# Two-layer graph network on one core: the last norms moved into the edge loop, edge features loaded ahead of the indices

## What was changed

A body of the edge loop from the 13th on takes the norms of one node tile (a "beat"): its sums are staged in tick 6, turned in tick 7, their statistics made in tick 8, the deviation in tick 9, scale and norm in the next body, where the second norm's statistics follow; the second norm of one tile shares the square root and the reciprocal with the first norm of the next. Beats 0 to 18 begin in bodies, the last tile is done behind the loop. `sumT1` starts from the turned `x1` and not from zero, so neither `x1` in DRAM nor its addition is needed. The four bases of a quad's windows are read by one call. A group's edge features are issued before its indices and wait for `edge_split` alone. POOL has no part in the norms; each tile is stored by itself, from ACT. The gathers of layer 1 wait for the table alone.

```diff
@@ SyncE: loads of a group
             def load_edges(q, g, i):
                 if not (static(g) and g < 2):
-                    for j in range(GROUP):
-                        sp.wait_ge(row_in[q * GROUP + j], 16 * i)
-                sp.dma_start(src_slot[:, q, :], src[g, :, :]).then_inc(src1_in[q], 16)
-                if not (static(g) and g < 2):
                     sp.wait_ge(edge_split, 2 * (g - 1))
                 for half in range(2):
                     sp.dma_start(edge_f[half * DE:(half + 1) * DE, q, :],
                                  edge_T[:, bass.ds(g * GE, GE)]).then_inc(edge_in[q], 16)
+                if not (static(g) and g < 2):
+                    for j in range(GROUP):
+                        sp.wait_ge(row_in[q * GROUP + j], 16 * i)
+                sp.dma_start(src_slot[:, q, :], src[g, :, :]).then_inc(src1_in[q], 16)
@@ ScalarE: layer 0
-                act.activation(sumT1[:, c, :], zero[:, 0:1].to_broadcast([P, NPAD]), ACT.Copy).then_inc(sums_zero, 1)
+                act.activation(sumT1[:, c, N:NPAD], zero[:, 0:1].to_broadcast([P, NPAD - N]), ACT.Copy).then_inc(sums_zero, 1)
...
-                act.dma_start(x1_dram[nodes(n), :], x1_s[0:T, :]).then_inc(x1_out, 16)
...
+                act.wait_ge(x1T_ready, n + 1)
+                act.activation(sumT1[:, :, nodes(n)], x1T[:, :, :], ACT.Copy).then_inc(sum1_begun, 1)
@@ ScalarE: one node tile per body
+            def stage_sums(beat):
+                if not (static(beat) and beat == 0):
+                    act.wait_ge(sum_turned, beat)
+                act.activation(f_sum[:, :, :], sumT1[:, :, nodes(beat)], ACT.Copy).then_inc(sum_staged, 1)
+            def deviation(beat):
+                halves = halves_of(beat)
...
+                act.activation(f_std[0:T, halves, :], f_mv[0:T, halves, 1:2], ACT.Sqrt,
+                               bias=eps[0:T, 0:1]).then_inc(fstd_ready, 1)
+            def norms(beat):
+                act.wait_ge(fshift_ready, beat + 1)
...
+                    act.activation(f_out[0:T, :], f_z[0:T, :], ACT.Identity, scale=f_rstd[0:T, 1, :],
+                                   bias=f_shift[0:T, 1, :]).then_inc(out_normed, 1)
...
+                    act.activation(f_z[0:T, :], bank[7][0:T, D:2 * D], ACT.Identity, scale=f_rstd[0:T, 0, :],
+                                   bias=f_shift[0:T, 0, :]).then_inc(z_normed, 1)
...
+                    act.dma_start(out[nodes(beat - 1), :], f_out[0:T, :]).then_inc(out_done, 16)
...
+                        if (m := beat_at(k, beat, 6)) is not None:
+                            act.wait_ge(sum1_added, QUAD * i)
+                            stage_sums(m)
+                        if (m := beat_at(k, beat, 9)) is not None:
+                            deviation(m)
+                        if (m := beat_at(k, beat, PER + 1)) is not None:
+                            norms(m)
@@ TensorE
+                    if windows == 1 and (m := beat_at(k, beat, 7)) is not None:
+                        turn_sums(m)
@@ VectorE
+            def residual(beat):
+                dve.wait_ge(z_normed, beat + 1)
+                dve.tensor_tensor(f_z[0:T, :], f_z[0:T, :], gamma_bc[0:T, :], ALU.mult).then_inc(gammas_in, 1)
+                dve.wait_ge(gammas_in, beat + 1)
+                dve.tensor_tensor(f_z[0:T, :], f_z[0:T, :],
+                                  f_xb[0:T, bass.ds(beat, 1), :].rearrange("p o d -> p (o d)"),
+                                  ALU.add).then_inc(r_ready, 1)
+            def bases_of(s, groups):
+                _, values = nc.values_load_multi_w_load_instructions(
+                    base_row[0:1, bass.ds(QUAD * s, groups)], engines=(mybir.EngineType.DVE,),
+                    min_val=0, max_val=NPAD - WIN)
+                return values
...
+                    if windows == 1 and (at := quad_at(k, i, 5)):
+                        bases[:] = bases_of(*at)
-                    added = [(at[0], four, base_of(QUAD * at[0] + four)) for lag in (6, 5)
+                    added = [(at[0], four, bases[four]) for lag in (6, 5)
...
+                        if (m := beat_at(k, beat, 8)) is not None:
+                            variance_of_sums(m)
+                        if (m := beat_at(k, beat, PER)) is not None:
+                            scale_and_shift(m)
+                        if (m := beat_at(k, beat, PER + 2)) is not None:
+                            residual(m)
+                        if (m := beat_at(k, beat, PER + 3)) is not None:
+                            variance_of_residual(m)
```

More of the change, by code:

```diff
@@ L20 @@
 DRAIN0 = 12
-BATCH = 4
+BEAT0 = 12
 WIN = 32
@@ L43, in build @@
     KB = C * NB
-    BATCHES = NT // BATCH
-    assert G % QUAD == 1 and NT * NODE_TILE == N and NT % BATCH == 0 and 2 * DE == P and KB == 8
-    assert G == NT // NODES_PER * PERIOD and BATCH == NODES_PER and PERIOD == RING0 * (NODES_PER + 1)
+    assert G % QUAD == 1 and NT * NODE_TILE == N and 2 * DE == P and KB == 8
+    assert G == NT // NODES_PER * PERIOD and PERIOD == RING0 * (NODES_PER + 1)
     GE = GROUP * P
     h_table = nc.dram_tensor("node_table", [N, 2 * D], F32, kind="Internal").ap()
-    x1_dram = nc.dram_tensor("x1_rows", [N, D], F32, kind="Internal").ap()
     xb_dram = nc.dram_tensor("x1_beta_rows", [N, D], F32, kind="Internal").ap()
@@ L138, in build @@
         sum_rows = sb("sum_rows", [P, D])
-        f_x = sb("f_x", [P, NT, D])
         f_xb = sb("f_xb", [P, NT, D])
-        f_sum = sb("f_sum", [P, 2, C, BATCH * NODE_TILE])
+        f_sum = sb("f_sum", [P, C, NODE_TILE])
+        f_z = sb("f_z", [P, D])
+        f_out = sb("f_out", [P, D])
         rows = sb("rows", [P, 2 * GROUP, 2 * D])
[L144 to L148, removed]
+        f_stats = sb("f_stats", [P, 2, 6])
+        f_mv = sb("f_mv", [P, 2, 2])
+        f_std = sb("f_std", [P, 2, 1])
+        f_rstd = sb("f_rstd", [P, 2, 1])
+        f_shift = sb("f_shift", [P, 2, 1])
         ident_set, iota_set, consts = sem("ident_set"), sem("iota_set"), sem("consts")
@@ L171, in build @@
         table_mm, table_ready = sem("table_mm"), sem("table_ready")
-        x1_out, table_out, xb_ready, xb_out = sem("x1_out"), sem("table_out"), sem("xb_ready"), sem("xb_out")
+        sum1_begun, table_out, xb_ready, xb_out = sem("sum1_begun"), sem("table_out"), sem("xb_ready"), sem("xb_out")
         src1_in = [sem(f"src1_in{q}") for q in range(2)]
@@ L183, in build @@
             sem("layer1_summed"))
[L184 to L190, removed]
+        xb_in = sem("xb_in")
+        sum_staged, sum_turned, z_normed, gammas_in, r_ready = (
+            sem(s) for s in ("sum_staged", "sum_turned", "z_normed", "gammas_in", "r_ready"))
+        fstats_ready, fvar_ready = ([sem(f"{s}{h}") for h in range(2)] for s in ("fstats_ready", "fvar_ready"))
+        fstd_ready, frstd_ready, fshift_ready, out_normed = (
+            sem(s) for s in ("fstd_ready", "frstd_ready", "fshift_ready", "out_normed"))
         passed = sem("passed")
@@ L242, in groups_before, with halves_of, static_not @@
             return PERIOD * i + RING0 * (m + 2 + (m == NODES_PER - 1))
[L244 to L257, removed]
+        def halves_of(beat):
+            return slice(0 if static_not(beat, NT) else 1, 1 if static(beat) and beat == 0 else 2)
+        def static_not(beat, value):
+            return not (static(beat) and beat == value)
         def ticks(eng, tick):
@@ L263, in ticks, with beat_at @@
                 for k in range(PER):
-                    tick(k, i)
-            with eng.Fori(2, QUADS - 1) as i:
+                    tick(k, i, None)
+            with eng.Fori(2, BEAT0) as i:
                 for k in range(PER):
-                    tick(k, i)
+                    tick(k, i, None)
+            for i in range(BEAT0, BEAT0 + 2):
+                for k in range(PER):
+                    tick(k, i, i - BEAT0)
+            with eng.Fori(BEAT0 + 2, QUADS - 1) as i:
+                for k in range(PER):
+                    tick(k, i, i - BEAT0)
             for k in range(PER):
-                tick(k, QUADS - 1)
+                tick(k, QUADS - 1, QUADS - 1 - BEAT0)
             for k in range(CHUNKS - PER * QUADS + 6):
-                tick(k, QUADS)
+                tick(k, QUADS, QUADS - BEAT0)
+        def beat_at(k, beat, when):
+            if beat is None or k != when % PER:
+                return None
+            beat = beat - when // PER
+            return beat if not static(beat) or 0 <= beat < QUADS - BEAT0 else None
         def chunk_at(k, i, lag):
@@ L364, in load_edges, with load_nodes @@
                                  edge_T[:, bass.ds(g * GE, GE)]).then_inc(edge_in[q], 16)
[L366 to L371, removed]
+                if not (static(g) and g < 2):
+                    for j in range(GROUP):
+                        sp.wait_ge(row_in[q * GROUP + j], 16 * i)
+                sp.dma_start(src_slot[:, q, :], src[g, :, :]).then_inc(src1_in[q], 16)
+            def load_nodes(n):
```

(189 more changed lines are left out.)

## The computation

```python
# layer 0, then layer 1, each with its residual and norm
msg0 = (x @ W[r])[src, etype]          # W[r] = sum over 4 bases of comp[r, b] * basis[b]
x1 = layernorm(x + segment_sum(msg0, dst) + x @ loop_weight + bias)
ei = concat([x1[src], edge_attr])                    # 256 + 64
core = relu(ei @ W1 + b1) @ W2 + b2
gate = sigmoid(ei @ Wg + bg)
z = layernorm(segment_sum(gate * core, dst) + x1) * gamma + beta
out = layernorm(x1 + z)
```

## The kernel as it stood

| | |
|---|---|
| time, median of 3 runs | 2003.9 us (2000.03 to 2005.49) |
| profiled execution's own time | 1991.2 us |
| its span | 1988.5 us |
| PE busy | 1567.2 us, 79% |
| PE weight loads | 1427.1 us, 72% |
| DVE busy | 1147.5 us, 58% |
| ACT busy | 692.3 us, 35% |
| POOL busy | 1228.4 us, 62% |
| granted PE clock, 900 to 1400 us | 0.99 |

### One profiled run, no edit

One profiled execution on the slowest core, in us unless ns is written; L12 is line 12 of the kernel. 1 busy time (PEld: TensorE's weight loads), 2 busy tenths in 40 slices (PEclk: granted clock), 3 DMA queues, 4 the chain that ended last, 5 costly groups with the idle time before them and its releaser, 6 DMA issues.

```text
span 1988.5 us, 38206 instructions
## 1 busy us (share of the span) xinstructions
PE 1567.2 (79%) x12004; PEld 1427.1 (72%) x12004; DVE 1147.5 (58%) x2456; ACT 692.3 (35%) x1213; POOL 1228.4 (62%) x1272
## 2 busy tenths in 40 slices
PE   3775676677667687698899989989999999889881
PEld 3665665666556576488888888888888888888870
DVE  5344344344344344367676776767667676767766
ACT  3000000000000000155555555555555555555553
POOL 7777777777777777355555555545555555555533
PEclk9788788788888788899999999999999999999995
DMA  5343444444344444376777677767767676666631
GB/s 159 102 125 114 118 126 120 117 124 122 106 123 122 113 120 121 109 203 183 196 201 206 197 202 194 198 184 198 204 186 202 186 191 186 192 193 188 198 105 52
DMA packets 160648, 312.35 MB, mean 157 GB/s; under 512 B 66382, under 2 KB 81827, under 8 KB 160583
## 3 DMA queue, kind: packets, MB, share of 16 engines
q0 software_dynamic: 80000, 245.84, 43.5%
q1 hardware_dynamic: 64157, 49.97, 9.8%
q10 hardware_dynamic: 16426, 15.82, 2.8%
HBM read 298.71 MB, written 12.80 MB: 157 GB/s over the span
## 4 chain that ended last, share of the span: by engine, by line
POOL 28%; PE 22%; issue 19%; DVE 14%; DMA 11%; DVEq 4%; ACT 1%; SPq 1%; POOLq 1%; ACTq 0%
POOL x_rows L411 27%; DMA edge_f<-in_edge_T 5%; DMA rows<-node_table,src_slot 4%; DVE edge_r L1134 4%; PE bank L791 4%; DVE h_lo L1206 4%; PE bank L819 3%; DVEq L974 3%; PE bank L852 3%; PE bank L850 3%; PE bank L851 2%; DVE msg L1191 2%; PE bank L836 2%; PE bank L722 1%; DVE rows L1203 1%
## 5 line engine op out<-in xcount | busy, mean ns | idle before, releaser
L429 POOL DMA_INDIRECT rows<-node_table,src_slot x625 | 592.0, 947 | 511.9 <-DVE msg L1191 280.3
L411 POOL DMA_INDIRECT x_rows<-in_x,src_slot x625 | 613.4, 981 | 193.9 <-issue 188.6
L722 PE MATMUL bank<-whot,x_rows 128*128 128x128 f32 x2500 | 407.8, 334 | 249.2 <-DMA x_rows<-in_x,src_slot 228.1
L722 PEld LDWEIGHTS bank<-whot,x_rows 128*128 128x128 f32 x2500 | 386.5, 245 | 288.5 <-issue 188.3
L852 PE MATMUL bank<-w_hi,h_lo 128*128 128x256 f32 x1250 | 350.9, 281 | 0.0
L850 PE MATMUL bank<-w_hi,h_hi 128*128 128x256 f32 x1250 | 349.8, 280 | 0.2 <-ACT bank L606 0.2
L851 PE MATMUL bank<-w_lo,h_hi 128*128 128x256 f32 x1250 | 349.7, 280 | 0.0
L1191 DVE TENSOR_TENSOR msg<-rows,bank 128x512 f32<-128x512 f32 x313 | 214.6, 686 | 200.6 <-PE bank L791 106.9
L601 ACT ACTIVATE rows<-rows 128x512 f32<-128x512 f32 x313 | 197.3, 630 | 218.8 <-DVE rows L1203 218.4
L819 PE MATMUL bank<-edge_r,we_hi 128*128 128x256 f32 x626 | 189.2, 324 | 91.1 <-DVE edge_r L1134 91.0
L1023 DVE TENSOR_TENSOR sumT<-sumT,bank 128x256 f32 x125 | 52.7, 422 | 343.4 <-PE bank L722 325.9
(11 more groups left out here) (98 smaller groups left out, 1869.5 us busy)
## 6 DMA issues: line engine op xcount, KB each, us to landing
edge_f<-in_edge_T SPq DMA_DIRECT2D x250, 160.0 KB
x_rows<-in_x,src_slot POOLq DMA_INDIRECT x625, 2.8
rows<-node_table,src_slot POOLq DMA_INDIRECT x625, 3.6
node_table<-table_s ACTq DMA_DIRECT2D x20, 250.0 KB
src_slot<-in_src SPq DMA_DIRECT2D x250, 2.5 KB, 1.8
xT_s<-in_xT ACTq DMA_DIRECT2D x20, 125.0 KB
x_rows<-x_s ACTq DMA_DIRECT2D x20, 125.0 KB
x_beta_rows<-xb_s ACTq DMA_DIRECT2D x20, 125.0 KB
```

Of the source, the lines that this page charges most:

```text
L411: pool.indirect_dma_start(out=x_rows[:, q * GROUP + j, :], out_offset=None, in_=x, in_offset=bass.IndirectOffsetOnAxis(ap=src_slot[:, q, j ...
L429: pool.indirect_dma_start(out=rows[:, ten, :], out_offset=None, in_=h_table, in_offset=bass.IndirectOffsetOnAxis(ap=src_slot[:, q, j:j + 1 ...
L722: last = pe.matmul(bank[5 + slot][:, c * NB * WIN:(c + 1) * NB * WIN], x_rows[:, q * GROUP + j, c * P:(c + 1) * P], whot[:, slot, j, :, :] ...
```

## On the chip

Faster: a run takes 4.5% less time than it did.

The kernel after takes 1911.5 us, median of 4 runs (1910.05 to 1913.75); the kernel before, timed beside it, 2002.3 us (2000.03 to 2005.49, 4 runs). The ratio is 0.9546, interval 0.9529 to 0.9564: 91 us less. The profiled execution after took 1911.64 us with a span of 1909.7 us, that of before 1991.2 us, 11 us under the median of its own kernel. The two traces therefore show 79 us of the 91.

A forecast was written before the change was run, and what follows sets the result against it. The prediction took TensorE and VectorE to share the limit inside the edge loop, with layer 0 bound by its gathers. From 2003.9 us it took 45, 33 and 15 off and added 57: 1968 us, range 1925 to 2004.

The forecast's parts named there:

- The earlier load: Edge loop: issuing the edge_f load behind an earlier split removes most waits for edge_r and edge_f, 45 us off.
- The bases: Edge loop: window bases read four at once instead of singly, 0.32 us each on the chain, 15 us off over 31 bodies.
- Behind the loop: After the edge loop: one tile's norms left instead of sixteen or more, 44 us becoming about 11, 33 us off.
- the closing part behind stays: End of kernel, behind the last norm: the closing part was taken as unchanged, so nothing off.
- Norms in bodies: Edge loop: 19 bodies take up norms, VectorE 2.5 us plus half a table load on the chain, 3 us each, 57 us added.
- The rival: Edge loop: table loads and in-order wait all on the chain, 105 us; load gives 15; 2031 us. Chance of slower 0.11.

## Looking back

### Why the prediction was wrong

Times of "the loop" are those of the edge loop of layer 1, from the first to the last full quad, in the profiled execution; a body is one pass of it, one quad.

**Main cause.** The kernel is 91 us faster because edge features are issued ahead of the indices and the window bases are read by one call. These two alone, put into the kernel before, took 85 us off (1995.4 to 1910.1 us), nearly as much as the whole change; by ratios they stand at 0.9572 and the whole change at 0.9546, with overlapping intervals. What they removed is idle time of TensorE: it stood still for 97 of the loop's 1037.7 us before, 87.1 of them in a wait for `edge_r`, and for 24 of 959.1 us with both parts, 17.8 of them in that wait. The norms in the loop are close to a wash: they lengthen the loop by 52.5 us (45.4 against the kernel with the two parts alone) and shorten what stands behind it by 47.5 us.

**Direction and shape: right; the sum: too small.** It was forecast that the earlier load removes waits, that the end behind the loop shrinks, and that norms in bodies give part of it back. All three are in the traces. The sum was 45 us off for the load, 15 for the bases and 33 behind the loop, and 57 on for the norms: 1968 us, with 1925 as its lower bound; 1911.5 came. Of the 56 us between, some 26 lie in what shortened the loop (60 forecast; with the norms taken out it was 1037.7 - 952.0 = 85.7 us shorter), 14 behind the loop, 5 in the price of the norms, and 11 between a trace and a median (below). The errors of the terms all point one way, so they added up.

**The earlier load, taken as 45 us: 59 us.** This step failed by its size. It took ScalarE's wait of 66.6 us for `edge_f` and kept two thirds, a discount for which it had no row. With the order changed alone that wait was gone altogether, the loop was 53.4 us shorter, and the kernel took 1935.3 instead of 1994.5 us. TensorE's wait for `edge_r`, which ScalarE and then VectorE make from that load, fell from 87.1 to 48.9 us in the loop.

**The bases, taken as 15 us: 22 us alone.** Four loads of about 302 ns on VectorE's sequencer became one of 346 ns, which is 27 us of its time over 31 bodies; the kernel took 1972.4 instead of 1994.5 us and the loop was 17.5 us shorter. Taken by itself the term was near, and most of what the two terms lack lies in their sizes: 59 and 22 us are 81, where 60 was forecast and 85 came with both. The sum also missed that both parts shorten one wait, since VectorE makes `edge_r` in program order behind those loads: 87.1 us of TensorE's time in the loop before, 48.9 with the order alone, 64.3 with the bases alone, 17.8 with both. The prediction quoted this wait, 84.9 us in 1,000, and priced the load by ScalarE's smaller one; the difference was the sign of a second cause.

**Behind the loop, taken as 33 us: 47.5 us.** The arithmetic was about right: 44 us from the first staging to the last norm became 7 (a tile was taken as 11). The step that failed is "the closing part behind stays". It shrank from 15.9 to 4.1 us. Of the 15.9 us from the last norm to the end of the span, some 7 were batches of 500 KB waiting for each other in one queue at 107 GB/s: with only the last batch stored 8.9 us were left. After the change the last store is one tile of 125 KB, issued at 1905.56 us of 1909.7.

**Norms in bodies, taken as 3 us or 57 us in all: 2.7 us or 52.5 us.** The size held, its parts didn't, and that is luck. The prediction let VectorE's eight instructions reach the chain whole, 2.5 us, and half of one table load, 0.6 us. With all norms made behind the loop, bodies took 31.64 instead of 34.37 us. Leaving the square root's table out brought them to 32.86 us, so the two table loads account for 1.5 us; at most the remaining 1.2 us go to VectorE's eight instructions (2.4 us of busy time), TensorE's turns and ScalarE's others, which no run takes apart. Part of it is a wait of TensorE for `h_lo`, 10.5 us in the loop; the loop with all norms made behind it shows none.

The Trainium skill, in ScalarE: Activation LUTs, section What ACT_TABLE_LOAD costs, states 1283 ns for a load and about 1380 ns of drain besides, 2.66 us for each switch; by that figure an estimate for two switches a body is 5.3 us. The traces agree with the 1283 ns and not with the drain: the activation before ended at 1881.97 us, the load began at 1881.99 us, ended at 1883.27, and the square root began at 1883.29.

**The rival, written as 2031 us, did not come.** It wanted both table loads and every wait on the chain, 5.5 us a body, and 15 us from the earlier load. The norms cost half of that, the load gave four times as much. Its sum is wrong besides: 2003.9 + 105 - 33 - 15 - 15 is 2046 us with the bases already in it, and the 2031 takes them off a second time.

**What the traces leave open.** The terms of the traces add up to 79 us: 33 in the loop, 47.5 behind it, less 2 elsewhere. The other 11 to 12 us of the 91 are the distance between the profiled execution before (1991.2 us) and the median of its kernel beside the change (2002.3 us); no trace shows where a slower run before spends them. In the experiments the kernel before took 1994.5 and 1995.4 us, 7 to 8 us under that median, so the absolute gain is known to some 10 us and the ratios are the safer figures.

### What to carry to other kernels

Where a load, a split and a product follow each other on three engines, read the wait of the engine that sets the pace, and look for every cause that feeds it. Here TensorE waited 84.9 us in 1,000 for `edge_r` and ScalarE 66.6 for the load behind it; a second cause, the bases, stood between, and the two parts together took 78.6 us off the loop. Before moving work from behind a loop into it, compare its price in a body with its price in batches behind; here both were about 50 us, and the gain only came against a version tile after tile (103 us behind the loop). A function that changes ScalarE's table in each body cost 1.5 us a body, 28 us of loop (22 us of the whole by ratios); another way to the root, one that stays in the loop's table, is the next thing to try (no run here does).

### What was not expected of the hardware

- Four registers loaded by one instruction of VectorE's sequencer took 346 ns, one register 302 to 306 ns. The Trainium skill gives about 600 ns as the floor of a `tensor_load` (DMA: Bandwidth & Descriptors, section Latency and other measured facts), without saying from which memory. For these loads from on-chip memory the trace shows about half.
- Stores of rows of 1 KB through one queue ran at 107 GB/s with a DMA share of 0.33, in the kernel before when nothing else ran, and with four of the five batches left unstored the kernel ended 7 us sooner behind its last norm.
- The pair of table loads, 2.57 us on an engine that was 57% busy in the loop before (282.6 of 500 us), still cost 1.5 us of a body: ScalarE's own idle time did not hide them. With the square root's table left out, VectorE's wait for ScalarE's `h_hi` fell from 35.3 to 7.4 us in the loop, and TensorE's wait for `edge_r` from 46.8 to 22.6 us.
